# Two-layer perceiver: first batch's score maxima taken one bank at a time between other work, and the loop's value products regrouped

### Which function is being tuned?

```python
x = x + _L0_xattn_ref(_layernorm(x), ctx_512, Wq, w_kc_q, w_kc_kv, W_qr, W_kr, Wo)

def _L0_xattn_ref(hidden_q, kv_c, Wq, w_kc_q, w_kc_kv, W_qr, W_kr, Wo):
    q_hk = (hidden_q @ Wq.T).reshape(b, s, H, K)
    q_big = jnp.einsum('bshk,hkq->bshq', q_hk, w_kc_q)
    kv_rope = kv_c * cos[None] + _rotate_half(kv_c) * sin[None]
    q_r = jnp.einsum('bshq,hqr->bhsr', q_big, W_qr)
    k_r = jnp.einsum('bld,hdr->bhlr', kv_rope, W_kr)
    attn = jax.nn.softmax(jnp.einsum('bhsr,bhlr->bhsl', q_r, k_r), axis=-1)
    ctx_c = jnp.einsum('bhsl,bld->bhsd', attn, kv_rope)
    ctx_lat = jnp.einsum('bhsd,hkd->bshk', ctx_c, w_kc_kv)
    return ctx_lat.reshape(b, s, H * K) @ Wo.T
...
# then attention, top-4 block FFN, cross attention, attention and top-2 experts, each on a layernorm of x
```

### What does the change do?

The lists that place work between the scores are replaced: values in smaller groups at more places, maxima, sums, queries, projection and the low and high parts of the keys at other steps. In a step, the next queries and the projection are issued ahead of the shift row. For batch 0 `first_max` replaces `find_max`: it fills one bank and waits for that bank alone, and the jobs, the transposes and the second half of the queries are cut into pieces between the calls. The transposes of the second group of rows (`turn_rows(1)`) go behind the query jobs 0 and 1. The shift row of batch 0 goes behind the first score product of the loop.

```diff
--- before.py
+++ after.py
@@ -33,22 +33,22 @@
 EPS = 1e-5
 
 
-VALUES_U = ({12: (0, 1, 2), 17: (3, 4, 5), 21: (6, 7), 25: (8, 9, 10, 11)},
-            {8: (0,), 12: (1,), 15: (2,), 16: (3, 4, 5, 6, 7), 25: (8, 9, 10, 11)})
-LAST_VALUES_U = 1
-LAST_VALUES = ((12,), (12,))
-HOLD_U = (8, 6)
-SUMS_U = (8, 4)
-MAX_U = ((3, 7, 10, 14, 17, 19, 21, 22), (3, 5, 8, 10, 13, 16, 17, 21))
-INVERT_STEP = (2, 6)
-NORM_STEP = (3, 7)
+VALUES_U = ({9: (0,), 13: (1,), 17: (2, 3, 4), 20: (5,), 24: (6, 7), 25: (8, 9, 10)},
+            {13: (0,), 15: (1, 2), 17: (3,), 19: (4,), 22: (5,), 24: (6, 7, 8), 25: (9, 10, 11)})
+LAST_VALUES_U = 5
+LAST_VALUES = ((11, 12), (12,))
+HOLD_U = (5, 5)
+SUMS_U = (5, 11)
+MAX_U = ((3, 7, 12, 15, 17, 19, 22, 23), (3, 6, 9, 12, 15, 18, 21, 24))
+INVERT_STEP = (1, 4)
+NORM_STEP = (1, 5)
 PRODUCT_STEP = (4, 8)
-QUERY_STEP = (5, 6)
-OUT_STEP = 8
-ROPE_K, KEY_LOW_K = (1, 1), (3, 6)
-KEY_HIGH_U = (12, 10)
-QUERY_U = (16, 19)
-OUT_U = 23
+QUERY_STEP = (3, 5)
+OUT_STEP = 7
+ROPE_K, KEY_LOW_K = (2, 1), (7, 6)
+KEY_HIGH_U = (15, 12)
+QUERY_U = (11, 15)
+OUT_U = 22
 SHIFT_U = 24
 
 
@@ -533,18 +533,19 @@
             cols(0)
             key_highs(0, 0)
             job(5)
-            cols(1)
             job(6)
             job(7)
+            cols(1)
             query_copy(0, 0)
             key_highs(1, 1)
             job(8)
             job(9)
             query_copy(0, 1)
             job(10)
-            for g in range(2, NG):
-                cols(g)
-                job(9 + g)
+            cols(2)
+            job(11)
+            cols(3)
+            job(12)
             job(13)
             shift_copy(0)
             walk(act, step)
@@ -669,28 +670,24 @@
 
         @block.tensor
         def _(pe):
-            def queries(tile, piece):
-
-                for pair in range(4):
+            def queries(tile, piece, pairs=range(4)):
+
+                for pair in pairs:
                     for c in range(2):
                         h = 4 * piece + pair
                         last = pe.matmul(w_bank[:, P * pair:P * pair + P], to_query[:, c, h, :, :].rearrange("p e d -> p (e d)"),
                                          y_cols[:, c, bass.ds(tile * P, P)], start=(c == 0), stop=(c == 1))
-                last.then_inc(query_ready, 1)
+                if 3 in pairs:
+                    last.then_inc(query_ready, 1)
 
             def find_max(n, j, s):
 
                 pair, part = divmod(s, 2)
                 first, end = KEY_HALVES[part]
-                if isinstance(n, int) and n == 0:
-                    if s % 4 == 0:
-                        pe.wait_ge(q_first_placed, 4 * s + 16)
-                elif s == 0:
+                if s == 0:
                     pe.wait_ge(q_max_placed[j], 16 * n + 16 * j)
-                if s == 0:
                     pe.wait_ge(keys_placed, 32 * (n + 1))
-                if not (isinstance(n, int) and n == 0 and s == 0):
-                    pe.wait_ge(max_taken, QT * 2 * n + 2 * s)
+                pe.wait_ge(max_taken, QT * 2 * n + 2 * s)
                 for col in range(0, end - first, 512):
                     w = min(512, end - first - col)
                     keys = slice(first + col, first + col + w)
@@ -700,6 +697,24 @@
                                          k_rows[of, keys], start=True, stop=True)
                         if col > 0:
                             last.then_inc(max_ready, 1)
+
+            def first_max(s, r):
+                pair, part = divmod(s, 2)
+                first, end = KEY_HALVES[part]
+                if s % 4 == 0 and r == 0:
+                    pe.wait_ge(q_first_placed, 4 * s + 16)
+                if s == 0 and r == 0:
+                    pe.wait_ge(keys_placed, 32)
+                if s > 0:
+                    pe.wait_ge(max_taken, 2 * (s - 1) + r + 1)
+                of = slice(DC * r, DC * r + DC)
+                queries_of = q_max[0][of, 2 * pair:2 * pair + 2, :].rearrange("p h s -> p (h s)")
+                k_rows = k_one[0] if r == 0 else k_both[0]
+                for col in range(0, end - first, 512):
+                    w = min(512, end - first - col)
+                    keys = slice(first + col, first + col + w)
+                    last = pe.matmul(m_bank[r][:, col:col + w], queries_of, k_rows[of, keys], start=True, stop=True)
+                last.then_inc(max_ready, 1)
 
             def shift_rows(n):
                 pe.wait_ge(shift_known, n + 1)
@@ -715,6 +730,10 @@
                 if u == 0:
                     pe.wait_ge(query_placed, QUERY_DMAS * (b + 1))
                 pe.matmul(out, k_both[j][:, keys], q_both[j][:, heads, :].rearrange("p h s -> p (h s)"), start=True, stop=False)
+                if isinstance(b, int) and b == 0 and u == 0:
+                    pe.wait_ge(query_low, 2)
+                    shift_rows(0)
+                    pe.wait_ge(job_copied, len(dests))
                 if u == 0:
                     pe.wait_ge(shift_placed, 16 * (b + 1))
                 pe.matmul(out, k_one[j][0:DC + 1, keys], q_shift[j][0:DC + 1, heads, :].rearrange("p h s -> p (h s)"),
@@ -762,6 +781,17 @@
                             values(b, j, t)
                         if u == SUMS_U[j] and behind:
                             add_keys(b - 1, 1 - j)
+                        if exists(b + 2) and j == 0 and u in QUERY_U:
+                            piece = QUERY_U.index(u)
+                            if piece == 1:
+                                pe.wait_ge(query_low, 2 * i + 3)
+                            elif behind:
+                                pe.wait_ge(norm_done, b)
+                            queries(i + 1, piece)
+                        if u == OUT_U and j == 0 and behind:
+                            if exists(b + 2):
+                                pe.wait_ge(query_low, 2 * i + 4)
+                            project(i - 1)
                         if exists(n) and u == SHIFT_U:
                             if j == 0 and behind:
                                 pe.wait_ge(x_added, i)
@@ -770,17 +800,6 @@
                             else:
                                 pe.wait_ge(norm_done, b)
                             shift_rows(n)
-                        if u == OUT_U and j == 0 and behind:
-                            if exists(b + 2):
-                                pe.wait_ge(query_low, 2 * i + 4)
-                            project(i - 1)
-                        if exists(b + 2) and j == 0 and u in QUERY_U:
-                            piece = QUERY_U.index(u)
-                            if piece == 1:
-                                pe.wait_ge(query_low, 2 * i + 3)
-                            elif behind:
-                                pe.wait_ge(norm_done, b)
-                            queries(i + 1, piece)
                         if not exists(n) and u == FIRST_U:
                             turn_first()
 
@@ -809,10 +828,10 @@
                 last.then_inc(joined, 1)
                 pe.matmul(m_bank[0][:, 2 * D:3 * D], own["bv1"][:, :], own["wo1_sum"][:, :], start=True, stop=True).then_inc(joined, 1)
 
-            def turn_rows(g):
+            def turn_rows(g, parts=range(2)):
 
                 pe.wait_ge(rows_ready, g + 1)
-                for c in range(2):
+                for c in parts:
                     if g >= 1:
                         pe.wait_ge(cols_copied, 2 * (g - 1) + c + 1)
                     for t in range(GT):
@@ -843,14 +862,15 @@
                 if 3 in pairs:
                     last.then_inc(job_ready, 1)
 
-            def out_job(g):
-                if g > 0:
+            def out_job(g, e):
+                if g > 0 and e == 0:
                     pe.wait_ge(job_copied, 10 + g)
-                for h in range(2 * g, 2 * g + 2):
-                    for half in range(2):
-                        last = pe.matmul(v_bank[DC * half:DC * half + DC, D * (h - 2 * g):D * (h - 2 * g) + D],
-                                         wkv[:, HH * half + h, :], wo[:, HH * half + h, :], start=True, stop=True)
-                last.then_inc(job_ready, 1)
+                h = 2 * g + e
+                for half in range(2):
+                    last = pe.matmul(v_bank[DC * half:DC * half + DC, D * e:D * e + D],
+                                     wkv[:, HH * half + h, :], wo[:, HH * half + h, :], start=True, stop=True)
+                if e == 1:
+                    last.then_inc(job_ready, 1)
 
             pe.wait_ge(key_weights_in, 32)
             for c in range(2):
@@ -863,40 +883,53 @@
             pe.wait_ge(wkc_in[1], 16)
             pe.wait_ge(job_copied, 4)
             joint_job(1)
-            turn_rows(1)
             pe.wait_ge(consts_in, 16 * CONSTS)
             pe.wait_ge(wq_in, 16)
             pe.wait_ge(job_copied, 6)
             query_job(0, 0, range(4))
             query_job(0, 1, range(4))
+            turn_rows(1)
             pe.wait_ge(job_copied, 8)
             queries(0, 0)
```

(47 more changed lines are left out.)

### Where does the old version spend its time?

How to read it: one execution, slowest core, us unless ns; L and a number is a source line. 1 busy time by engine, 2 the same in 40 slices (tenths; PEclk the granted TensorE clock), 3 DMA queues, 4 the chain that set the end, 5 groups by cost and what they waited for, 6 DMA issues and landing times. The chain is left out here.

```text
span 1704.8 us, 24900 instructions
## 1 busy us (share of the span) xinstructions
PE 1617.6 (95%) x7938; PEld 705.7 (41%) x7938; DVE 1099.7 (65%) x1755; ACT 696.0 (41%) x1305; POOL 1095.7 (64%) x484
## 2 busy tenths in 40 slices
PE   7799999999999999999999999999999999999998
PEld 7333332332323323333233332333665654665554
DVE  6557567675676656765667567668655677654776
ACT  2344445344454454444544445344424420424320
POOL 1199999999999999999999999992101200001300
PEclk9799999999999999999999999999999999999999
DMA  9423222223232232322223222110621000021000
GB/s 299 144 68 80 71 72 71 60 64 80 66 76 59 56 90 56 76 59 72 74 56 79 71 68 73 50 36 15 266 57 30 16 1 13 14 59 29 2 1 25
DMA packets 122842, 113.21 MB, mean 66 GB/s; under 512 B 74970, under 2 KB 104994, under 8 KB 121636
## 3 DMA queue, kind: packets, MB, share of 16 engines
q1 hardware_dynamic: 122788, 112.50, 24.1%
HBM read 44.43 MB, written 2.16 MB: 27 GB/s over the span
## 5 line engine op out<-in xcount | busy, mean ns | idle before, releaser
L446 POOL TENSOR_TENSOR shared<-shared 128x1024 f32<-128x1024 f32 x372 | 919.7, 2472 | 39.0 <-ACT shared L509 12.0
L578 DVE TENSOR_REDUCE maxes<-m_bank 128x1 f32<-128x801 f32 (+1 forms) x512 | 482.5, 984 | 347.3 <-PE m_bank L699 347.1
L509 ACT ACTIVATE shared<-s_bank 128x512 f32<-128x512 f32 (+1 forms) x832 | 470.6, 596 | 531.5 <-PE s_bank L720 521.6
L731 PE MATMUL v_bank<-shared,kv_both 128*64 128x512 f32 (+1 forms) x1664 | 396.9, 604 | 0.0
L717 PE MATMUL s_bank<-q_both,k_both 128*128 128x512 f16 (+1 forms) x832 | 325.1, 391 | 24.2 <-ACT shared L509 24.2
L720 PE MATMUL s_bank<-q_shift,k_one 65*128 65x512 f16 (+1 forms) x832 | 319.9, 384 | 1.6 <-DMA q_shift<-shift_row 1.6
L717 PEld LDWEIGHTS s_bank<-q_both,k_both 128*128 128x128 f16 (+1 forms) x832 | 81.3, 98 | 353.8 <-ACT shared L509 235.7
L1187 POOL TENSOR_TENSOR xs<-xs,xmax 128x512 f32<-128x512 f32 x32 | 33.4, 1042 | 254.8 <-DVE xmax L1406 254.8
L731 PEld LDWEIGHTS v_bank<-shared,kv_both 128*64 128x64 f32 (+1 forms) x1664 | 104.1, 136 | 207.3 <-issue 170.2
L699 PE MATMUL m_bank<-k_one,q_max 64*128 64x512 f16 (+2 forms) x512 | 131.7, 338 | 9.7 <-DVE maxes L578 8.7
L699 PE MATMUL m_bank<-k_both,q_max 64*128 64x512 f16 (+2 forms) x512 | 131.7, 338 | 0.0
(11 more groups left out here) (171 smaller groups left out, 1626.8 us busy)
## 6 DMA issues: line engine op xcount, KB each, us to landing
kv_both<-kv_next SPq DMA_DIRECT2D x32, 416.0 KB, 2.7
k_both<-k_turned SPq DMA_DIRECT2D x32, 400.2 KB, 3.3
raw<-in_ctx SPq DMA_DIRECT2D x32, 384.0 KB
q_both<-q_hi SPq DMA_DIRECT2D x128, 64.0 KB, 2.0
k_one<-k_turned SPq DMA_DIRECT2D x32, 200.1 KB, 2.9
wo<-in_wo SPq DMA_DIRECT2D x2, 2048.0 KB, 10.7
q_max<-q_hi SPq DMA_DIRECT2D x64, 64.0 KB, 1.8
q_shift<-q_lo SPq DMA_DIRECT2D x64, 64.0 KB, 2.0
```

Of the source, the lines that this page charges most:

```text
L446: pool.tensor_tensor(sums[j][0:rows(k), :, :], before[0:rows(k), :, :], probs[k % RING][0:rows(k), :, :], ALU.add).then_inc(sum_added, 1)
L509: act.activation(probs[k % RING][0:n_rows, half, :], s_bank[u % 2][0:n_rows, :], ACT.Exp).then_inc(exp_done, 1)
L578: dve.tensor_reduce(maxes[:, g, part:part + 1], m_bank[r][:, 0:end - first], AX.X, ALU.max).then_inc(max_taken, 1)
L731: last = pe.matmul(v_bank[DC * half:DC * half + DC, :], kv[j][0:rows(t), t, :], probs[t % RING][0:rows(t), half, :], start=(t == 0), stop= ...
```

### How long did it take before?

| | |
|---|---|
| time, median of 3 (lowest to highest) | 1710.38 us (1703.12 to 1710.73) |
| the profiled execution's own time | 1706.63 us |
| its span | 1704.8 us |
| TensorE busy | 1617.6 us (95%) |
| GpSimd busy | 1095.7 us (64%), nearly all of it before 1160 us |
| VectorE busy | 1099.7 us (65%) |
| ScalarE busy | 696.0 us (41%) |
| mean granted TensorE clock | 0.992 |

### What did the forecast say?

TensorE sets the loop's pace, GpSimd close behind. Groups +7 us, fewer bare stretches -6 to -9, shorter waits -8 to -10: loop about -9; beginning -3 to -4; sum -12 to -13: 1698 us, 1685 to 1715 in 8 of 10 cases.

### Faster or slower?

The edit hardly moved the run time (-0.36%).

| | before | after |
|---|---|---|
| time, median of 11 each | 1707.95 us (1703.12 to 1710.73) | 1700.92 us (1698.96 to 1703.75) |
| ratio, 95% interval | | 0.9964 (0.9955 to 0.9973) |
| the profiled execution's own time | 1706.63 us | 1702.49 us |
| its span | 1704.8 us | 1700.7 us |

The change made the kernel faster by 0.36%, about 6 us: clear of noise, but within the half per cent that the prediction called "same". The medians are 7 us apart.

A forecast was written before the change was run, and what follows sets the result against it.

The forecast's parts named there:

- "same": Whole kernel: a time within half a per cent of before, given a chance of 0.30.
- TensorE bounds the loop, GpSimd close behind: Loop: TensorE sets the pace; GpSimd, 269.58 us busy in 280, binds after some 40 us of gain over 1100 us.
- Fewer and shorter waits, 14 to 19 us over the loop: Loop: stretches of three or more bare scores, four to three a pair, -6 to -9 us; other waits shorter, -8 to -10.
- The waits for the maxima: Loop: fuller spacing shortens TensorE's waits on maxima, the projection's addition and the shift, together -8 to -10 us.
- The price of a float32 group, +0.15 us each, +7 us in all: Loop: a pair of batches goes from 16 to 19 separate groups, 0.15 us each, +7 us over 16 pairs.
- The product's own 0.215 us: Loop: each fp32 value product holds TensorE 0.215 us, from four in 1.01 us and twelve in 2.73.
- the way to "slower" that the prediction named: Even batch: key sums moved to score 5 meet GpSimd barely done; 1.5 us a pair, 24 us, 1722 us; slower 0.13.
- The beginning, -3 to -4 us: Before the loop: alternating banks hide VectorE's 0.6 us pauses, -3 us; little of its 3.95 us idle time counts.

### Why was the prediction only partly right?

**What the kernel gained, and where.** The change made the kernel 0.36% faster, about 6 us (ratio 0.9964, interval 0.9955 to 0.9973). The main cause is the new placement of work in the loop. With the new lists and the old beginning the kernel took 0.9974 of the time of before (0.9961 to 0.9987); with the new beginning and the old lists 1.0007 (0.9996 to 1.0019). In the steady loop a pair of batches went from 69.78 to 69.42 us, because TensorE waits less: 0.97 us less in a pair, paid for with three more float32 groups (a group is the value products that stand together between two scores). Over the 13 steady pairs that is 4.7 us. The two halves of the change, put together, give 0.9974 x 1.0007 = 0.9981 and not 0.9964; the three intervals are wide enough for that, so whether the halves help each other is open.

**TensorE bounds the loop, GpSimd close behind: right.** Moving TensorE's work and nothing else moved the length of the pair. One more float32 group on TensorE lengthened the odd batch of every steady pair by 0.26 us; one group less, which left three scores in a row with nothing between (bare scores), lengthened it by 0.55 us. GpSimd was busy 269.39 us of 280 after, against 267.77 before, and TensorE waited for it only once between 120 and 1120 us in one trace of the changed kernel and never in the other:

```profile
400.00:680.00 280.00, 273.77 (x1334) 90.52 (x1332) 186.74 (x175) 135.79 (x244) 269.39 (x114) 1.00 0.26 69
```

```profile
400.00:680.00 280.00, 270.65 (x1326) 91.62 (x1324) 182.75 (x173) 133.64 (x242) 267.77 (x114) 1.00 0.26 69
```

The first row is after, the second before; the fifth busy time is GpSimd's.

**Fewer and shorter waits, 14 to 19 us over the loop: right in size, not in every part.** In one steady pair the time that TensorE lost between a score and the next instruction went down by 0.97 us (from 3.26 to 2.29, read from starts, counting what is over 0.22 us ahead of a score and over 0.31 us ahead of other work). 16 times 0.97 is 15.5 us. Of the stretches of three or more bare scores that cost a wait, one of four in a pair is gone, and so are all waits ahead of the shift row (7.1 us between 120 and 1120 us). The waits for the maxima, which the prediction had shorter too, grew from 3.1 to 4.5 us there, and to 5.6 in the second trace.

**The price of a float32 group, +0.15 us each, +7 us in all: too small.** The prediction took the 0.15 us behind a group (twelve products in 2.73 us, four in 1.01) and left out the 0.09 us that TensorE loses ahead of one, where it goes over from a score to another kind of work (0.31 us from start to start instead of 0.22). Splitting one group, with no wait changed, cost 0.26 us. In the change itself the pair shows (0.97 - 0.36) / 3 = 0.20 us for each of the three, 9.8 us over 16 pairs. The product's own 0.215 us held: (2.73 - 1.01) / 8. The Trainium skill, in "TensorE: Matmul & The Clock Gate", section "Wait — 56ns, not 53.3ns?", gives 215.7 ns from start to start for back-to-back matmuls of 512 columns at full clock. This trace agrees.

**The ends of the loop: left out.** The prediction multiplied one pair by 16. The last batch, which has no maxima to spread, became longer by 1.15 us (36.14 to 37.29): TensorE now reaches the transposes of the next part's rows before VectorE has normalised them.

```profile
1159.59 1.06 PE L811 MATMUL m_bank<-ident,y 128*128 128x128 f32 x8 [1.50 <-DVE y L100]
```

And the key sums at score 5 waited for GpSimd once, in the third batch of the first trace:

```profile
146.37 1.08 PE L759 MATMUL w_bank<-shared,ones 128*64 128x512 f32 x4 [1.48 <-POOL shared L446]
```

So the way to "slower" that the prediction named, sums that come before GpSimd is done, exists, but it struck at most once and not in each pair (in the second trace of the changed kernel not at all); 1.5 us, not 24.

**The beginning, -3 to -4 us: wrong.** The prediction had the alternating banks hide VectorE's pauses between its reductions, and so start the loop earlier. The reductions did follow each other more closely where TensorE was fast, but the loop did not start earlier. The second product of the first score, behind which the scores run on, started at 71.00, 71.24 and 71.96 us in three traces of before and at 73.01 and 71.01 us in two of after, and with the new beginning alone the whole kernel gained nothing (1.0007). The first of the three of before, then the two of after:

```profile
71.00 0.61 PE L720 MATMUL s_bank<-q_shift,k_one 65*128 65x512 f16 x1 [1.63 <-DMA q_shift<-shift_row]
```

```profile
73.01 0.58 PE L739 MATMUL s_bank<-q_shift,k_one 65*128 65x512 f16 x1 [2.90 <-DMA q_shift<-shift_row]
```

```profile
71.01 0.59 PE L739 MATMUL s_bank<-q_shift,k_one 65*128 65x512 f16 x1 [2.73 <-DMA q_shift<-shift_row]
```

The prediction's sum for the beginning had no term for TensorE, neither for its clock nor for the shift row behind the first score product. From that product to the second passed 2.2 us before and 3.4 and 3.5 us after. And in the first trace of the changed kernel the granted clock was 0.53 from 46 to 60 us (0.76 in the second, 0.88 in all three of before), just where the pieces between the maxima run; eight products of the second rows' queries took 2.07 us there.

```profile
50.46 1.20 PE L678 MATMUL w_bank<-y_cols,to_query 128*128 128x128 f32 x4
...
51.59 0.84 PE L716 MATMUL m_bank<-k_both,q_max 64*128 64x512 f16 x2
52.37 2.07 PE L678 MATMUL w_bank<-y_cols,to_query 128*128 128x128 f32 x8
```

What TensorE did before the clock fell: in the first trace of the changed kernel it came to the first maximum at 41.8 us instead of 44.4 and waited 2.89 us there for the queries to land (0.53 before). In the second it waited 1.24 us there and 1.40 us ahead of the second maximum for VectorE:

```profile
42.96 0.39 PE L716 MATMUL m_bank<-k_one,q_max 64*128 64x512 f16 x1 [1.24 <-DMA q_max<-q_hi]
...
45.92 0.62 PE L716 MATMUL m_bank<-k_one,q_max 64*128 64x512 f16 x2 [1.40 <-DVE maxes L579]
```

All five traces with the transposes of the second rows behind the query jobs have 2.6 to 2.9 us of such waits, and a clock that fell between 45 and 49 us for 7 to 14 us; in the four with the old beginning it fell between 49 and 51 us for 3.4 us. With the transposes put back ahead of the query jobs the wait was 0.25 us and the clock was 1.00 until 68 us. So the waits are the likely cause of the early fall; as that last case is one trace, it is not shown. Nor is it shown that the early fall costs the kernel anything: with the transposes put back its time did not measurably change (0.9957, interval 0.9941 to 0.9972, against 0.9964), and the first score came at 67.08 us, against 69.58 and 67.50 in two traces of the changed kernel.

**The first batch: not foreseen, and in large part chance.** In the first traces it was 41.74 us before and 38.30 after, which looked like a gain of the change. Two further traces of the kernel before gave 40.95 and 39.30 us, one of the kernel after 41.19: the stretch at 1.2 GHz in which the loop begins ends at different times in equal kernels. The Trainium skill, in "TensorE: Matmul & The Clock Gate", section "What's actually happening", calls low the default state that activity releases, and says that the point of release varies from run to run. The traces agree that the point varies: near 87, 80 and 81 us in three of one kernel. They do not show activity alone releasing it: with the new beginning and the old lists TensorE was busy for 10.00 of the 10.00 us from 80 to 90 us, at a granted clock of 0.55. Whether the new lists also make this batch shorter in the mean is open: six traces with them have 37.07 to 41.19 us, four with the old ones 39.30 to 43.04.

**The sum.** By the last projection, the end of the part that the change touches, three traces of before stand at 1188.98 us in the mean and two of after at 1184.82: -4.2 us. Of that -1.5 us had come by the start of the second batch (109.83 to 108.29), no more than one kernel varies between traces; -3.8 us from there to the last batch; +1.15 us in the last. The timed difference is 4.6 to 7.7 us by its interval. The 2 us between were not located. The code behind the last projection is the same, and it took 515.4, 516.1 and 515.5 us before, 516.1 and 513.2 after. There too the granted clock differed: the last 4 us of each trace left aside, it fell once, twice and once before, for 3.4 us each time, and twice and not at all after. The forecast of -12 us was about twice what was measured: the beginning gave none of its 3 to 4 us, and the groups and the ends of the loop took about 5 us more than was reckoned. The forecast time, 1698 us, came nearer to the measured 1700.92 than that by luck: it was reckoned from 1710.38 us, the median of three runs, and with eleven runs the kernel before stands at 1707.95.

### What carries over to other kernels?

When fillers are spread between the steps of a software pipeline on TensorE, count both sides of each switch: a separate float32 group cost 0.24 to 0.26 us here beyond its products, and a third step in a row with nothing between cost 0.55 us, so a split pays only where it breaks up such a row. Read the steady period from starts of like instructions many pairs apart, where it repeats to a few hundredths of a microsecond, and test placements there. Do not credit a change with a stretch in which the granted clock is low before a second trace of the same kernel has shown how much that stretch moves by itself.

### What was not expected of the hardware?

The granted clock fell to half twice between 44 and 90 us in nine of the ten traces, whichever kernel (once with the transposes put back), and the length of its low stretches differed between executions of the same kernel: the second one ended near 87, 80 and 81 us in three of one kernel, near 80 and 84 in two of the other. Among the traces of before the start of the second batch moved by 1.5 us (110.51 to 109.02). And the clock could stay at half while TensorE showed no idle time: 10.00 us busy of 10.00 at 0.55 between 80 and 90 us, with the new beginning alone.

A printed idle time of 0.39 us for TensorE stood for 0.55 us from start to start. The waits in a list give the number and the cause, the starts give the price.
